# An audio tower: the high part of the experts' activations rounded on Pool instead of on ScalarE

### What is the reference?

```python
h = tok(x, gamma, beta, w, b)      # 87 of 125 tokens of each batch, by score
h = h + attn(_layernorm(h), ...)   # 12 heads of 64
h = h + ffn(_layernorm(h), ...)

def ffn(x, shared_gate, shared_up, shared_down, routed_gate, routed_up, routed_down, router_w, routing_bias):
    shared_out = silu(x @ shared_gate) * (x @ shared_up) @ shared_down
    probs = sigmoid(x @ router_w + routing_bias)
    scores, indices = top_k(probs, 2)          # of 3 experts
    scores = scores / scores.sum(axis=-1, keepdims=True)
    combine_w = (one_hot(indices, 3) * scores[..., None]).sum(axis=-2)
    g = einsum('bsh,ehi->ebsi', x, routed_gate)
    u = einsum('bsh,ehi->ebsi', x, routed_up)
    out_e = einsum('ebsi,eih->ebsh', silu(g) * u, routed_down)
    return shared_out + einsum('ebsh,bse->bsh', out_e, combine_w)
```

### What does the change do?

ScalarE no longer makes `h_hi`. Pool's `low_hidden` becomes `split_hidden`: it waits for the activation, makes `h_hi` by multiplying with 1.0 into the fp32r tile, waits for that, and then makes `h_lo` as before. Pool's order is otherwise the same.

```diff
--- before.py
+++ after.py
@@ -625,11 +625,6 @@
                     wait(act, S["h_los"], g, HC, c - 3)
                 af(th[:, c % 4, :], bank(GU0 + 2 * (c % 2), 128, TOK), ACT.Tanh, scale=0.5).then_inc(S["tanhs"], 1)
 
-            def high_hidden(g, c):
-
-                wait(act, S["hts"], g, HC, c + 1)
-                af(h_hi[:, c, :], th[:, c % 4, :], ACT.Copy).then_inc(S["h_his"], 1)
-
             def out_features(g, c):
 
                 wait(act, S["pv_pe"], g, PH, c + 1)
@@ -657,10 +652,6 @@
                         tanh_gate(g + -1, 2 * k + 1)
                     if attn and k in (1, 3, 5):
                         out_features(g, k - 1)
-                    if ffn and k >= 1:
-                        high_hidden(g + -1, 2 * k - 1)
-                    if ffn and k < PH:
-                        high_hidden(g + -1, 2 * k)
                     if not ffn and k < PH:
                         split_experts(2 * k)
                         split_experts(2 * k + 1)
@@ -1137,8 +1128,10 @@
                                     w_rest[D2:2 * D2, cols].bitcast(F32), ALU.subtract).then_inc(S["e_los"], 1)
                     pool.wait_ge(S["e_los"], m + 1)
 
-            def low_hidden(g, c):
-
+            def split_hidden(g, c):
+
+                wait_apart(pool, S["hts"], g, HC, c + 1, S["passed_p"])
+                q.tensor_scalar(h_hi[:, c, :], th[:, c % 4, :], 1.0, None, ALU.mult).then_inc(S["h_his"], 1)
                 wait(pool, S["h_his"], g, HC, c + 1)
                 q.tensor_tensor(h_lo[:, c, :], th[:, c % 4, :], h_hi[:, c, :].bitcast(F32),
                                 ALU.subtract).then_inc(S["h_los"], 1)
@@ -1153,10 +1146,10 @@
                     gather(g + 1)
                 if ffn:
                     for c in range(3):
-                        low_hidden(g + -1, c)
+                        split_hidden(g + -1, c)
                     router_pick(g + -1)
                     for c in range(3, 7):
-                        low_hidden(g + -1, c)
+                        split_hidden(g + -1, c)
                 else:
                     wait(pool, S["ld_h"], g + 1, 16 * NT, 16 * NT)
                     for m in range(8):
@@ -1165,12 +1158,12 @@
                     ln_rstd(g + 1, "x")
                 if ffn:
                     for c in range(7, HC - 1):
-                        low_hidden(g + -1, c)
+                        split_hidden(g + -1, c)
                 else:
                     for m in range(8, len(EP)):
                         split_low(m)
                 if ffn:
-                    low_hidden(g + -1, HC - 1)
+                    split_hidden(g + -1, HC - 1)
                 if nxt2:
                     score_rstd(g + 2)
                 if ffn:
```

### Where does the old version spend its time?

How to read it: one execution, slowest core, us unless ns; L and a number is a source line. 1 busy time by engine, 2 the same in 40 slices (tenths; PEclk the granted TensorE clock), 3 DMA queues, 4 the chain that set the end, 5 groups by cost and what they waited for, 6 DMA issues and landing times.

```text
span 2313.4 us, 59543 instructions
## 1 busy us (share of the span) xinstructions
PE 2194.0 (95%) x18560; PEld 2075.0 (90%) x18560; DVE 1705.3 (74%) x5326; ACT 1322.1 (57%) x5147; POOL 797.3 (34%) x1189
## 2 busy tenths in 40 slices
PE   3699999999999999999999999999999999999997
PEld 3599999999999899999999999989999999999997
DVE  4477777777777777777777777777777777777765
ACT  2565555665555665555665555665555665555662
POOL 1433323333323333323333323333323333323322
PEclk9599999999999999999999999999999999999999
DMA  4211110011110011110011110011110011110000
GB/s 113 74 31 36 35 31 21 16 34 34 34 32 21 16 34 34 34 30 22 17 34 34 34 31 22 17 34 34 34 30 21 18 34 34 34 30 21 16 21 10
DMA packets 60803, 72.25 MB, mean 31 GB/s; under 512 B 14820, under 2 KB 46820, under 8 KB 60760
## 3 DMA queue, kind: packets, MB, share of 16 engines
q1 hardware_dynamic: 51544, 63.02, 10.2%
q0 software_dynamic: 9216, 8.69, 1.6%
HBM read 28.78 MB, written 8.55 MB: 16 GB/s over the span
## 4 chain that ended last, share of the span: by engine, by line
PE 55%; issue 13%; POOL 11%; DVE 10%; ACT 8%; DMA 2%; POOLq 0%; DVEq 0%; SPq 0%; ACTq 0%
PE ps L491 14%; PE ps L402 13%; PE ps L504 8%; PE ps L405 7%; ACT p L612 6%; PE ps L473 4%; POOL h L1085 4%; DVE nmx L828 3%; POOL h_lo L1143 3%; PE ps L450 2%; DVE xn L805 2%; PE ps L365 2%; PE ps L425 1%; PE ps L433 1%; ACT pT L619 1%
## 5 line engine op out<-in xcount | busy, mean ns | idle before, releaser
L1143 POOL TENSOR_TENSOR h_lo<-th,h_hi 128x348 fp32r<-128x348 f32 x384 | 366.0, 971 | 511.6 <-ACT h_hi L631 510.8
L612 ACT ACTIVATE p<-ps,nmx 87x87 f32<-87x87 f32 x1536 | 489.4, 337 | 43.4 <-DVE nmx L828 40.9
L473 PE MATMUL ps<-yT,w_hi 128*128 128x348 f32 x1536 | 494.3, 323 | 0.0
L473 PE MATMUL ps<-yT,w_rest 128*128 128x348 f32 x1536 | 369.2, 322 | 0.0
L491 PE MATMUL ps<-w_down,h_hi 128*116 128x384 f32 x1152 | 331.0, 343 | 0.0
L612 ACT ACTIVATION_READ_ACCUMULATOR p<-ps,nmx 87x1 f32 x1536 | 322.5, 210 | 0.0
L473 PE MATMUL ps<-yT,w_lo 128*128 128x348 f32 x768 | 278.8, 363 | 31.9 <-DVE th L850 29.8
L1085 POOL DMA_INDIRECT h<-in_x_dram,idx x96 | 126.4, 1317 | 478.7 <-issue 430.2
L473 PEld LDWEIGHTS ps<-yT,w_hi 128*128 128x128 f32 x1536 | 291.3, 190 | 0.0
L473 PEld LDWEIGHTS ps<-yT,w_rest 128*128 128x128 f32 x1536 | 268.9, 189 | 0.0
L491 PE MATMUL ps<-w_down,h_lo 128*116 128x256 f32 x1152 | 260.8, 281 | 0.0
(11 more groups left out here) (118 smaller groups left out, 4556.6 us busy)
## 6 DMA issues: line engine op xcount, KB each, us to landing
v<-vt SPq DMA_DIRECT2D x64, 240.0 KB
xt<-in_x_dram SPq DMA_DIRECT2D x32, 336.0 KB
v<-vt SPq DMA_DIRECT2D x64, 144.0 KB
out_dram<-acc SPq DMA_DIRECT2D x32, 252.0 KB
v<-vt SPq DMA_DIRECT2D x64, 48.0 KB
v<-vt SPq DMA_DIRECT2D x64, 39.0 KB
v<-vt SPq DMA_DIRECT2D x64, 30.0 KB
h<-in_x_dram,idx POOLq DMA_INDIRECT x96, 4.1
```

Of the source, the lines that this page charges most:

```text
L473: last = mm(dst, w[:, c0:c0 + 128], yT[:, xk, :], start=(k == 0), stop=(k == 4))
L612: af(p[:, u % 2, b, :], ps[0:KEEP, u % 2, b * KEEP:(b + 1) * KEEP], ACT.Exp, scale=-1.0, bias=nmx[:, u // 2 % 2, u % 2, b:b + 1], accum_ou ...
L1143: q.tensor_tensor(h_lo[:, c, :], th[:, c % 4, :], h_hi[:, c, :].bitcast(F32), ALU.subtract).then_inc(S["h_los"], 1)
```

### How long did it take before?

| what | value |
|---|---|
| time, median of 3 runs | 2313.56 us (2313.51 to 2313.69) |
| profiled execution, its time and its span | 2315.16 us, 2313.4 us |
| PE busy | 2194.0 us (95%) |
| DVE busy | 1705.3 us (74%) |
| ACT busy | 1322.1 us (57%) |
| POOL busy | 797.3 us (34%) |
| granted TensorE clock, mean | 0.987 of full speed |
| POOL L1143, low part h_lo, 384 times | 971 ns each; POOL idle before it 511.6 us, 510.8 us of it ended by ACT h_hi L631 |
| ACT L631, high part h_hi, from 1000 to 1145 us, 27 times | 499 ns each |
| DVE L805, normalising, 192 times | shortest 366 ns, median 374 ns, longest 1464 ns |
| DVE L908, reciprocal for the router | idle before it 43.8 us in 30 times, for POOL den L1118 |

### Faster or slower?

New time over old: 1.0044, so close to no change.

The changed kernel took 2323.74 us (median of 6 runs, 2322.11 to 2325.43) against 2313.53 us for the kernel before in the same session: 1.0044 times, interval 1.0031 to 1.0057. It is 10.2 us slower, where I had forecast 28 us less.

What follows compares the result with a forecast made beforehand. TensorE was taken to bound the kernel; about 0.9 of 1.55 us a step back, 27 us over 30 steps, plus 1 to 2 us in the last step: 2313.6 - 28 = about 2286 us, range 2270 to 2308.

Steps and rivals of the forecast that it cites:

- TensorE bounds the kernel, and its 42 us of waits are nearly all there is to gain: From 240 to 2180 us TensorE waits 26.5 us for DVE's products and 15.6 us for pT copies, about 1.55 a step.
- ScalarE's relief lets the pT copies come in time: Taking 12 copies of 0.499 us and their waits for DVE out of ScalarE's order removes delays before TensorE.
- The low part's 0.971 us halves for one input: Each of 12 added one-input operations on Pool takes an estimated 0.5 us, at most 0.97, from the two-input low part's 0.971.
- The router's chain on Pool starts about 1 us sooner: Pool no longer waits for ScalarE, so the chain behind the low parts, for which DVE stood 1.41 us, starts earlier.
- The low parts of chunks 7 and 8 are out of the way of the normalising: On Pool they should end near 995, shrinking the clash with DVE's normalise operations from 1.95 to about 0.6 us.
- The th buffers come free in time: Buffers of th stay free in time: the fifth tanh starts 6 us after the first low part began.
- The way to a slower kernel: Rounding on Pool costs 1.5 us or more or slows DVE, th comes free late: about 2330 us; chance of slower 0.13.

### Why was the prediction wrong?

The main cause of the outcome is Pool's time. The one-input rounding of 128x348 took 1117 ns on Pool, where I had put 0.5 us, at most 0.97. That is the step that failed, and most of the miss follows from it. Where Pool rounded only 16 columns, in 372 ns, the kernel took 2290.96 us, 23 us less than before. With a power of 3 elements put ahead of each such rounding, which takes 914 ns of Pool's time and moves hardly any data, it took 2324.14 us, as long as the changed kernel (2323.74 us). What separates 2290.96 from 2324.14 us is Pool's time alone: the 203 multiplications of DVE that started during a power took 516 to 519 ns, as they do alone.

- **TensorE bounds the kernel, and its 42 us of waits are nearly all there is to gain.** Right in kind, too low in size. The run with 16 columns, the best of all, still had 24.5 us of waits: they fell by 17.6 us, and the execution in which they were counted was 27.9 us shorter than that of the kernel before (2285.5 against 2313.4 us; the medians differ by 23). The idle time leaves out a part of each stand; one of 0.39 us delayed the next matmul by 0.60 us.
- **ScalarE's relief lets the pT copies come in time.** Right. pT is ScalarE's copy of the transposed attention weights. TensorE's wait for them fell from 15.6 us to none that the profile counts. What the relief is worth shows when Pool's load is added to the kernel before without it: 2357.9 us, against 2323.7 with it.
- **The low part's 0.971 us halves for one input.** Wrong: 1117 ns. Half as many inputs did not mean half the time on this engine; the one-input arithmetic in the trace of before had 9 elements (0.2 to 0.5 us), and none was of this size. The Trainium skill, "GPSIMD Engine Reference", section 4.1, calls one-input work on this engine roughly line-rate; here it took longer than the two-input operation on the same tile, and the measurement decides.
- **The router's chain on Pool starts about 1 us sooner.** Wrong, through the same number. The chain is a row of small operations that pick the experts, and DVE waits for its last sum. Three chunks on Pool ahead of it take 6.27 us from the last gather, where waiting for ScalarE had made it 5.73. DVE's wait for the chain rose from 1.41 to 1.94 us, and TensorE's stand behind it from 0.39 to 0.98 us. From 240 to 2180 us TensorE's wait for DVE rose from 26.5 to 43.1 us, which took the gain at pT back. With the three first chunks' high parts left on ScalarE the kernel took 2304.82 us, 9 us less than before: these three cost 19 of the 33 us that lie between 2290.96 and 2323.74.
- **The low parts of chunks 7 and 8 are out of the way of the normalising.** Half right. DVE's three normalising operations took 1.71 instead of 2.19 us, but Pool was still in the low part of chunk 7, until 998.82, when they began at 997.96; TensorE's stand of 0.42 us behind them stayed.
- **The th buffers come free in time.** Right in the middle of the run, wrong at its end. In the last 166 us ScalarE waited 9.4 us, in 5 waits, for low parts before it could write th; the kernel lost 1.2 us there where I had expected 1 to 2 us back.
- **The way to a slower kernel.** I gave it about 2330 us, by th buffers that come free late or by slowed operations of DVE, at a rounding of 1.5 us or more. The loss came by the router's chain, which I had counted as a gain, at a rounding of 1.12 us.

Even a rounding of 372 ns gave 2291 us, so at the 0.5 us that I had assumed, the 2286 us were somewhat too low as well. On a straight line between the two measured points, 33 us for 745 ns, 0.5 us gives about 2297 us, and my upper bound of 0.97 us gives 2317 us, past the 2308 us at which my range ended. Both are estimates. The range did not carry the bound that I had put on its largest unknown.

Of the 9.1 us between the profiles, 4.7 lie in two steps in which the gather's data land late. There the granted TensorE clock fell to about 0.79 of full speed over 8 us, a mean of stretches at 2.4 and at 1.2 GHz; in the kernel before, it stayed at 1.00. TensorE had stood 2.09 us just before the first fall, and 2.14 and 1.48 us before the second. The kernel before stood 2.27 and 2.24 us in the same steps without a fall, so the stand alone does not explain it, and why the clock fell is left open. The run with 16 columns had the falls in the same two steps and was still the fastest.

### What carries over to other kernels?

An engine that is busy for a third of the time can still be late: count the work that stands on it ahead of the one short result that others wait for, not its share of the span. Before work is moved off a loaded engine, find the receiver's duration for exactly that shape; where no row has it, let the range of the forecast reach as far as the bound on it does. What can be moved may be a part: here the nine later roundings on Pool and the first three on ScalarE gave 9 us, and all twelve on Pool lost 10. And when a delay is taken away by reordering, look at what the shifted work now lies beside.

### What did the runs show of the hardware?

A one-input multiply from float32 to fp32r of 128x348 took 1117 ns on Pool (shortest 1069), a two-input subtraction of the same size 955 ns, a one-input operation of 128x16 268 to 372 ns (means of three runs), and a power of 3 elements on 116 partitions 914 ns. From 16 to 348 columns the one-input operation grows by about 745 to 850 ns, 2.2 to 2.6 ns a column.

DVE's operation with two inputs in SBUF waits for Pool's low part: with the router's chain put behind two chunks, p (the attention weights times the reciprocal of their sum) took 1.23 us instead of 0.52 and ended 0.38 us after Pool's operation. The same end, 0.37 to 0.39 us after the low part, stands in all 95 cases of that trace in which p started during one and over 0.1 us before its end. The Trainium skill, "SBUF — State Buffer", section "SBUF: two separate sides", describes the pair of ports that VectorE and GpSimd share as a lock which the first to start holds for its whole instruction, also against a VectorE operation with two SBUF inputs where GpSimd reads SBUF. The rows of the low part agree with it; the mean over the run, 704 instead of 538 ns, shows what it does to p once the two come to lie side by side. The rows of two other operations of Pool that read SBUF do not, and there the measurement decides. None of 203 p that started during a power took over 519 ns. Of 184 that started during a rounding in the changed kernel half took 518 ns or less, and the longest 777.
